# Four heads in four column tiles in layer 0, a 64-row mask in layer 1, earlier loads and a new step table in a four-layer transformer kernel

## The diff under test

1. Layer 0's `pv` takes two items at once. It stands where the second item's `pv` stood and issues four heads, one in each column tile, for the first 128 keys and then four for the second. PT has four buffers in place of three, and the copies wait for pairs.
2. Layer 1's mask product uses 64 rows of ones and 64 rows of mask for each head, of which DVE sets all but one to zero at the start of phase P (`zero`).
3. SP: the copy of x and the raw loads stand behind the stores of early keys and values; layer 2's Wk, Wv and Wq are loaded at the end of phase F and Wout alone in phase P; `reload(0)` comes first in phase P, the last two reloads later.
4. The scatter of an expert waits for DVE's first half before its first two DMAs and for the second before the others.
5. Layer 1's and 2's key and value weights have a semaphore of their own, and TIMES has new numbers for every step.

```diff
-                   (n + 3, 3, "turn", (n,)), (n + 4, 4, "pv", (n,))]
+                   (n + 3, 3, "turn", (n,))]
+            if n % 2:
+                ev.append((n + 4, 4, "pv", (n // 2,)))
...
-            v.wait_ge(sig("a_pvp"), n - 2)
+            v.wait_ge(sig("a_pvp"), n // 2 - 1)
...
-            p.wait_ge(sig("a_pt0"), n + 1)
-            p.wait_ge(sig("a_pt1"), n + 1)
+            p.wait_ge(sig("a_pt0"), 2 * m + 2)
+            p.wait_ge(sig("a_pt1"), 2 * m + 2)
             for kc in range(2):
-                for k, g in enumerate(tiles):
-                    lo = 128 * cc + 32 * g
+                for g in range(4):
+                    lo, pt = 128 * cc + 32 * g, self.PT[(2 * m + g // 2) % 4]
                     i = mm(c.ps[32 * g:32 * g + 32, 4, 128 * kc:256], ve[:, kc, lo:lo + 32],
-                           pt[:, k, 256 * kc:256 + 128 * kc], start=(e == 0 and kc == 0), stop=(e == 1 and kc == 1),
+                           pt[:, g % 2, 256 * kc:256 + 128 * kc], start=(e == 0 and kc == 0), stop=(e == 1 and kc == 1),
...
-        for i in range(4):
-            sp.e.dma_start(self.acc_v[:, 8 * i:8 * i + 8, :], c.x[:, 8 * i:8 * i + 8, :]).then_inc(sig("f_acc"), 16)
...
         for i, m in enumerate(EARLY1):
             sp.wait_ge(sig("f_kev"), i + 1)
             sp.e.dma_start(c.kv_d[0][i], self.KV[i % 4]).then_inc(sig(f"f_kes{i % 4}"), 16)
...
+        for i in range(4):
+            sp.e.dma_start(self.acc_v[:, 8 * i:8 * i + 8, :], c.x[:, 8 * i:8 * i + 8, :]).then_inc(sig("f_acc"), 16)
...
         sp.wait_ge(sig("f_qw"), 48)
+        sp.wait_ge(sig("f_dnp"), 16)
+        load_cross(c, sp, 2, 0)
+        load_cross(c, sp, 2, 1)
...
-            g.wait_ge(sig("f_ys"), 2 * e + 2)
...
             for i in range(4):
+                g.wait_ge(sig("f_ys"), 2 * e + 1 + i // 2)
...
+        if first:
+            v.e.memset(self.mb.bitcast(F32), 0.0).then_inc(sig("zero"), 1)
...
-                    i = mm(out[:, h, 0:256], c.onb[64 * h:64 * h + 1, :], self.mb[64 * h:64 * h + 1, 256 * b:256 * b + 256],
+                    i = mm(out[:, h, 0:256], c.onb[64 * h:64 * h + 64, :],
+                           self.mb[64 * h:64 * h + 64, 256 * b:256 * b + 256],
                            start=False, stop=True)
...
-    "pe": {"late": -6, "c1.turn_x": -2.196, "c1.qk": -1.753, "c1.scores": -0.062, "c1.turn": 4.033,
+    "pe": {"late": -6, "c1.turn_x": -3.107, "c1.qk": -1.643, "c1.scores": 0.089, "c1.turn": 4.286,
...
-        self.a1.sync_small(sp)
-        self.f2.sync_begin(sp)
+        reload(0)
+        self.f2.sync_begin(sp)
+        self.a1.sync_small(sp)
```

More of the change, by code:

```diff
@@ L326, in sync @@
         walk(self.order, {"load_x": load_x, "fetch": fetch, "empty": empty, "ahead": lambda e: experts.load_expert(sp, e)})
-        load_cross(c, sp, 1)
+        for part in range(3):
+            load_cross(c, sp, 1, part)
         sp.wait_ge(sig("a_xs"), 16 * 12)
@@ L351, in spread @@
             g.wait_ge(sig(f"a_n{b % 2}"), 16 * (b // 2 + 1))
-            g.wait_ge(sig("a_pvp"), 8 * (b - 1))
+            g.wait_ge(sig("a_pvp"), 4 * (b - 1))
             for e in range(2):
@@ L462, in turn, with pv @@
         def turn(n):
-            s.wait_ge(sig("a_pvp"), n - 2)
+            s.wait_ge(sig("a_pvp"), n // 2 - 1)
             s.wait_ge(sig("a_tp"), 2 * n + 2)
[L465 to L469, removed]
+            s.e.activation(self.PT[n % 4][:, 1, :], self.M["t", n, 1][:, 0:384], ACT.Copy).then_inc(sig("a_pt1"), 1)
+        def pv(p):
+            if p % 2:
+                b, cc = p // 4, p // 2 % 2
                 s.wait_ge(sig("a_outp"), b - 1)
-                s.wait_ge(sig("a_pvp"), n + 1)
+                s.wait_ge(sig("a_pvp"), p + 1)
                 s.e.activation(self.OT[b % 2][:, cc, :], c.ps[:, 4, 0:256], ACT.Copy).then_inc(sig("a_oT"), 1)
@@ L644, in sync @@
         sp.wait_ge(sig("f_sct"), 32)
+        for i, m in enumerate(EARLY1):
+            sp.wait_ge(sig("f_kev"), i + 1)
+            sp.e.dma_start(c.kv_d[0][i], self.KV[i % 4]).then_inc(sig(f"f_kes{i % 4}"), 16)
+            j = self.early_b.index(m // 8) + 2
+            if m // 8 not in [k // 8 for k in EARLY1[i + 1:]] and j < len(self.early_b):
+                sp.wait_ge(sig("f_kep"), i + 1)
+                context(j)
         for i in range(4):
@@ L656, in sync @@
                        a["w8T"].bitcast(U8).rearrange("(k p) n -> p k n", p=128)).then_inc(sig("f_mk"), 16)
[L657 to L663, removed]
         for e in range(2, 8):
@@ L818, in early @@
             _, wk, wv, _ = cross_weights(c, 1)
-            p.wait_ge(c.sig("w1"), 64)
+            p.wait_ge(c.sig("w1k"), 32)
             p.wait_ge(sig(f"f_kc{j % 2}"), 16 * (j // 2 + 1))
@@ L1152, in vector, with load_cross @@
                 v.wait_ge(sig("f_qd"), e - 3)
-def load_cross(c, sp, layer):
+def load_cross(c, sp, layer, part):
     a = c.a
@@ L1161, in load_cross @@
         srcs = (a["L2_Wq"], a["L2_Wkv"][:, 0:1024], a["L2_Wkv"][:, 1024:2048], a["L2_Wout"])
-    for dst, src in zip(cross_weights(c, layer), srcs):
-        sp.e.dma_start(dst, src.rearrange("(k p) n -> p k n", p=128)).then_inc(c.sig(f"w{layer}"), 16)
+    dsts = cross_weights(c, layer)
+    for i in ((1, 2), (0,), (3,))[part]:
+        sp.e.dma_start(dsts[i], srcs[i].rearrange("(k p) n -> p k n", p=128)
+                       ).then_inc(c.sig(f"w{layer}" + ("k" if part == 0 else "")), 16)
 def cross_weights(c, layer):
@@ L1292, in sync_small @@
                                a["L1_inv_temp"][h:h + 1, :].broadcast_to([64, 8])).then_inc(sig("small"), 16)
+            sp.wait_ge(sig("zero"), 1)
             for row in (0, 64):
@@ L1608, in qk @@
             bank, cx = enter((P, "qk", 8 * b + g)), self.CX[b % 2]
-            t.wait_ge(c.sig(f"w{self.layer}"), 64)
+            t.wait_ge(c.sig(f"w{self.layer}k"), 32)
+            t.wait_ge(c.sig(f"w{self.layer}"), 32)
             t.wait_ge(sig("xT"), b + 1)
@@ L2048, in __init__ @@
         steps = {k: v for q in parts for k, v in q.steps().items()}
-        steps.update({"late": [((0,), 2)], "weights": [((0,), 0)], "reload": [((i,), t) for i, t in enumerate((-20, -13, -12, -11))]})
+        steps.update({"late": [((0,), 2)], "weights": [((0,), 0)], "reload": [((i,), t) for i, t in ((1, -13), (2, -1), (3, 8))]})
         self.order = {e: timetable(times, steps) for e, times in TIMES.items()}
@@ L2066, in late @@
             self.a2.sync_small(sp)
+        reload(0)
+        self.f2.sync_begin(sp)
         self.a1.sync_small(sp)
-        self.f2.sync_begin(sp)
-        walk(self.order["sp"], {**self.a1.sync(sp), **self.a2.sync(sp), "reload": reload, "weights": lambda _: load_cross(c, sp, 2),
+        walk(self.order["sp"], {**self.a1.sync(sp), **self.a2.sync(sp), "reload": reload, "weights": lambda _: load_cross(c, sp, 2, 2),
                                 "late": late})
```

16 lines of the change are left out of this document (8 added, 8 removed), and 48 rows, old and new, of tables (EARLIER, TIMES).

## The computation

```python
x = x + _L0_xattn_ref(_layernorm(x), ctx, ctx, W1, W2, 16)       # 16 heads of 16, causal
x = x + _L0_ffn_ref(_layernorm(x), Wg, W1, W2, W3)               # 8 experts, each takes its 512 best rows
x = x + _L1_xattn_ref(_layernorm(x), ctx, ctx, mask, ...)        # 16 heads of 64, softmax over the 32 best keys
x = x + _L1_ffn_ref(_layernorm(x), ...)                          # weights and activations rounded
x = x + _L2_xattn_ref(_layernorm(x), ctx, ...)                   # 16 heads of 64
x = x + _L2_ffn_ref(_layernorm(x), ...)                          # rounded to fp8 values
x = x + _L3_xattn_ref(...); x = x + _L3_ffn_ref(...)             # one head of 256; 8 experts, 2 for each row
```

## Where the time went without the edit

| what | us |
|---|---|
| median of 3 runs (3391.97 to 3395.51) | 3395.2 |
| the profiled execution's own time | 3399.79 |
| its span, first instruction to last | 3398.1 |
| PE busy | 3058.9 (90%) |
| DVE busy | 2562.1 (75%) |
| ACT busy | 2341.5 (69%) |
| POOL busy | 2119.9 (62%) |

### One profiled run, no edit

How to read it: one execution, slowest core, us unless ns; L and a number is a source line. 1 busy time by engine, 2 the same in 40 slices (tenths; PEclk the granted TensorE clock), 3 DMA queues, 4 the chain that set the end, 5 groups by cost and what they waited for, 6 DMA issues and landing times.

```text
span 3398.1 us, 63456 instructions
## 1 busy us (share of the span) xinstructions
PE 3058.9 (90%) x19239; PEld 2162.9 (64%) x19271; DVE 2562.1 (75%) x9485; ACT 2341.5 (69%) x7209; POOL 2119.9 (62%) x3576
## 2 busy tenths in 40 slices
PE   8999977968978999999989999999999897997984
PEld 5666655536756776676666666666667554774873
DVE  5666645537999999999999999999999854552334
ACT  6777621106989999989989999989989873331111
POOL 5666502434877887888888888788788752015125
PEclk9999988988999999999999999999999998996997
DMA  3310152543100000000000000000000011002787
GB/s 126 110 62 29 53 186 80 135 119 122 54 26 1 4 11 12 4 12 12 4 21 12 6 12 17 15 6 11 8 19 11 25 44 47 22 15 98 237 261 250
DMA packets 145179, 195.60 MB, mean 58 GB/s; under 512 B 13219, under 2 KB 119228, under 8 KB 144700
## 3 DMA queue, kind: packets, MB, share of 16 engines
q1 hardware_dynamic: 132422, 166.35, 15.2%
q0 software_dynamic: 12288, 25.18, 2.8%
q10 hardware_dynamic: 128, 0.00, 0.0%
HBM read 127.38 MB, written 62.53 MB: 56 GB/s over the span
## 4 chain that ended last, share of the span: by engine, by line
DVE 30%; PE 24%; ACT 15%; POOL 7%; issue 7%; DMA 2%; another core or an unknown queue 1%; SPq 1%; POOLq 0%; ACTq 0%; DVEq 0%
DVE s_W L1446 5%; DVE s_W L1450 4%; DVE s_W L1432 3%; DVE s_W L1463 3%; DVE s_W L1428 2%; DVE s_W L1437 2%; PE ps L1672 2%; PE ps L1648 2%; ACT s_W L1564 2%; ACT s_W L1546 2%; POOL s_W L1369 2%; PE ps L2775 2%; PE ps L2764 2%; POOL s_W L228 2%; ACT s_W L1538 2%
## 5 line engine op out<-in xcount | busy, mean ns | idle before, releaser
L1369 POOL TENSOR_SCALAR s_W<-s_W 128x256 f32<-128x256 f32 x512 | 590.6, 1154 | 70.4 <-ACT s_W L1538 22.2
L1446 DVE MATCH_REPLACE8 s_W<-s_W 128x256 f32<-128x256 f32 x1024 | 410.0, 407 | 0.0
L1648 PE MATMUL ps<-s_W 64*128 64x256 f32 x2048 | 360.8, 428 | 37.2 <-ACT s_W L1511 19.3
L1373 POOL TENSOR_TENSOR s_W<-s_W 128x256 f32<-128x256 f32 x512 | 373.8, 751 | 20.5
L1450 DVE MAX8 s_W<-s_W 128x8 f32<-128x256 f32 x1024 | 379.6, 411 | 0.0
L1660 PE MATMUL ps<-s_idf,s_W 128*128 128x128 f32 x2048 | 329.5, 284 | 21.5 <-ACT s_W L1555 20.1
L1660 PEld LDWEIGHTS ps<-s_idf,s_W 128*128 128x128 f32 x2048 | 226.0, 141 | 164.4 <-issue 120.9
L1572 ACT ACTIVATE s_W<-ps 128x512 f32<-128x512 f32 x512 | 320.3, 626 | 4.7 <-PE ps L1660 2.6
L1564 ACT ACTIVATE s_W<-ps,s_W 128x256 f32<-128x256 f32 x512 | 242.3, 490 | 110.2 <-DVE s_W L1463 109.6
L1546 ACT ACTIVATE s_W<-s_W 128x256 f32<-128x256 f32 x512 | 263.9, 535 | 56.4 <-POOL s_W L1373 50.9
L363 POOL TENSOR_SCALAR s_W<-s_W 128x128 f32<-128x128 f32 (+1 forms) x512 | 210.0, 429 | 123.4 <-DVE s_W L400 122.1
(11 more groups left out here) (397 smaller groups left out, 7975.7 us busy)
## 6 DMA issues: line engine op xcount, KB each, us to landing
s_W<-in_ctxT SPq DMA_DIRECT2D x82, 256.0 KB, 2.8
s_RA<-in_L_expert SPq DMA_DIRECT2D x36, 514.0 KB
s_W<-keys_values SPq DMA_DIRECT2D x114, 128.0 KB, 2.1
s_RC<-in_L_expert SPq DMA_DIRECT2D x18, 514.0 KB
keys_values<-s_W SPq DMA_DIRECT2D x33, 256.0 KB, 2.0
s_RC<-expert_in SPq DMA_DIRECT2D x31, 256.0 KB
keys_values<-s_RC SPq DMA_DIRECT2D x24, 256.0 KB, 2.0
expert_in<-s_W SPq DMA_DIRECT2D x4, 1280.0 KB, 6.3
```

Of the source, the lines that this page charges most:

```text
L1369: at.append(g.did(g.e.tensor_scalar(cm[:, h, :], sc[:, h, :], sm[:, 48 + 8 * h + 7:48 + 8 * h + 8], NEG, ALU.is_lt, ALU.mult)))
L1373: g.e.tensor_tensor(cm[:, h, :], cm[:, h, :], sc[:, h, :], ALU.add).then_inc(sig("cut"), 1)
L1446: cut_at.append(v.did(v.e.match_replace(out=cut[:, h, :], in_to_replace=m8[rnd][h], in_values=cut[:, h, :], imm_value=-3e38)))
L1648: i = mm(out[:, h, 0:256], q[64 * h:64 * h + 64, :], k[64 * h:64 * h + 64, :], start=True, stop=not first)
```

## On the chip

The edit saved 1.4% of the run time.

The changed kernel takes 3346.7 us (median of 4 runs, 3340.7 to 3350.6) against 3395.4 (4 runs, 3392.0 to 3396.0): the ratio is 0.9857, 95% interval 0.984 to 0.9874. The forecast was 3347. The kernel before has one profiled execution, so each difference rests on a single execution of it. Each boundary is the start or end of a group of PE's instructions in the two timelines, or SP's first DMA of phase P.

A forecast was written before the change was run, and what follows sets the result against it. PE was taken to bound nearly all of phase A, and DVE most of phase P. Terms −4 −14.5 +2 −3.5 −2.5 −15.5 −2 −8 = −48 gave 3351.8 against the profile, 3347 against the median; range 3333 to 3364.

The forecast's parts named there:

- a batch is then 24.50: Phase A: the chain through ACT still closes every two slots, so a batch falls only 0.16 us; −4 in all.
- The search: Phase F: the copy behind all stores ends PE's 13.88 us wait for a context; −14.5, sums never over 4 apart.
- Bounds 0 and +3.8: Phase F, first gather: the moved copy runs beside it and delays it; +2, at most all PE's gather waits together.
- The experts: Phase F: scatters start 3.4 us earlier, so four of five 0.9 us gather waits go; −3.5, bounds 0 and −3.8.
- 3.4 earlier at the start is 3.4 earlier at the end if the transfers land as fast: End of phase F: the last scatters start earlier and so open the barrier earlier; −2.5, bounds −3.4 and +1.
- The start of phase P: First rows of x come first and PE waits for no context, so layer 1's first scores come earlier; −15.5.
- In the steady part DVE is the bound, and it is worth nothing there: Phase P, 64-row mask: saved shape changes pay only while PE makes 33 early groups; −2, bounds 0 and −3.3.
- my 8: Phase P, new table: moving layer 2's projections takes part of DVE's 32.1 us wait for scores; −8, bounds −32 and +8.
- Half rate of four tiles: Rival, phase A: four column tiles don't run side by side, +38 us, giving 3385; chance 0.10.
- a new wait at the start of phase P: Rival: a wait for Wout or the mask gives back up to 13 of the 15.5 us, giving 3360; chance 0.06.
- DVE starved by the table: Rival, phase P: the new table makes DVE idle in the steady part, 73 us added, giving 3428; chance 0.07.
- The rival of a larger gain by the table: Rival, phase P: DVE's waits for transposed scores all go, 24 us more, giving 3323; chance 0.08.

The follow-up runs named there:

- d1_wlate: The changed kernel with layer 2's Wk, Wv and Wq loaded in phase P behind the first rows of x and the small loads: 3344.4 us, ratio 0.9826.
- c1_table: The changed kernel with the old step table numbers of PE, ACT, DVE and POOL, SP's new ones kept: 3371.3 us, ratio 0.9908.
- c2_maskrow: The changed kernel with layer 1's mask product over one row again, the 64 rows still made: 3365.2 us, ratio 0.9891.
- d4_act: The changed kernel with ACT's copy of transposed probabilities ahead of the newest item's exponentials in phase A: 3310.4 us, ratio 0.9723.

## Afterwards

### Why the prediction was right or wrong

**Phase A: right in mechanism, and mostly in size.** Four heads cost what two did, and the chain through ACT took it all. The step "a batch is then 24.50" failed by 0.18: a batch stayed at 24.68, since two of its four pairs start 0.15 after the copy and not 0.06. (The sum's 0.79 for four heads stood in none of its rows, which have 0.77; it is what was measured.) So the size was met by luck in part: the −3.7 of the table is 1.2 at the end of the phase and 2.7 in the second batch, which varies by itself. The wait ahead of a pair is 0.8 us and not the "some 1.5" that the text expected: a pair frees 0.77.

**The search: right,** −14.2 for −14.5, with one gap between sums of 4.0, the limit that was set.

**The first gather: mis-sized.** "Bounds 0 and +3.8" took PE's waits as the limit and misread them: the view began behind the first expert, so "in all eight experts" left out that one's own 3.9, and the six waits together were 7.7. It was +4.8, since POOL's gather, issued 519.3 to 529.3, met DMA engines that were full to 531. The copy in pieces shows that all of it was the copy.

**The experts: right in the waits,** all of which went, −2.3 for −3.5 in one execution; not resolved beyond the spread.

**The end of phase F: wrong, beyond its bounds.** "3.4 earlier at the start is 3.4 earlier at the end if the transfers land as fast" was the step; the last issue came 2.9 earlier, but the rows landed 6.7 us later behind it. The bound of +1 supposed half the rate for the scatter. The Trainium skill's rule of turns packet by packet ("DMA: Bandwidth & Descriptors", "Queues, rings and completion order") had rightly spoken for the upper bound, but the time went beyond it: from 722 to 726 the rows show 9 packets of the scatter against 270 of the weights, which are not turns one by one. Whether the scatter's queue had work to offer then, and what else held it, the rows don't tell. d1_wlate, without the weights there, has the barrier where the early half would put it, 2.9 us nearer the last product than before.

**The start of phase P: right,** −15.8 for −15.5; the clearing of the mask took 1.76 us under the landing of x, and PE waited for no context.

**Mask and table: right in direction, wrong in size.** The failed step is "In the steady part DVE is the bound, and it is worth nothing there". With the old table no gain shows (c1_table against before). With the new one DVE waits directly for the scores, and 0.1 us at each change of rows, rightly estimated, gives 13 to 19 us (c2_maskrow). The table by itself gave 10 for my 8. The parts were costed one by one, and what they do to each other was missed.

**The sum: right in part by luck.** Its terms missed by +9 in phase F and −19 in phase P, and between the profiled executions the change is −59 for the −48 forecast. The two errors have opposite signs; over all executions with the changed code in phase P the second is −13 to −19. That the median fell on 3347 all the same is the spread besides: the profiled execution before lay 4.4 above its median, the one after 6.0 below.

**The rivals.** Half rate of four tiles, a new wait at the start of phase P and DVE starved by the table were all answered no: 0.79 us for four heads, no wait for a context, DVE idle 2 in 100 of the steady stretch. The rival of a larger gain by the table came half true, with the mask: DVE's wait for scores fell by 17 of 32 us and its wait for ACT by 11, but phase F gave some of it back. PE's freed time shows in phase A only when ACT's order is changed too (d4_act).

### What to carry to other kernels

Time taken off an engine that looks 99% busy can turn into waiting at once, if a chain of the same length runs through the others: look at what ended last ahead of the step and which step stands ahead of that one in its engine's order. Here one place in ACT's list was worth some 36 us with the freed time, and 2 to 7 without it. Two edits that meet in one wait have no separate prices; cost them with and without each other. A bulk load that fills idle time is placed by what it runs beside: here the 3 MB of weights cost the small scatter that ends phase F 6.7 us, and the 4 MB copy cost the first gather 4.8, which four pieces of it didn't.

### What was not expected of the hardware

A scatter of 0.52 MB on the software queue moved 9 packets in four microseconds while 1.05 MB of weights went through on the hardware queue, and the barrier that waits for it came 12.0 us behind its last issue in place of 5.3; what held it in the queue is not shown. Four column tiles of 32 columns took 0.79 us for sixteen instructions, where two took 0.77 for eight. Going from a product over 64 rows to one over a single row and back cost PE 0.1 us each way. And phase E, the same code in every kernel here, took between 534.7 and 552.9 us from one execution to the next, more than most single terms of the sum.
